# The projection of a group's values and their copy stand one unit later

## The edit

`project_v` of group g on TensorE and `copy_values` of group g on ScalarE stand in tick 4g-6 and no longer in tick 4g-7, at the same place within the tick; the order of the banks follows. No instruction is added or taken away.

```diff
@@ at_tick
-            g = attention(front(tick, -7))
+            g = attention(front(tick, -6))
             uses += [("v", g)] * (g is not None)
```

## The computation

```python
q, k, v = ln_mod(x) @ Wq + bq, ln_mod(src) @ Wk + bk, ln_mod(src) @ Wv + bv
p = softmax(einsum('bhqd,bhkd->bhqk', q, k) * D ** -0.5)
x = x + gate * (einsum('bhqk,bhkd->bqhd', p, v).reshape(B, T, H) @ Wp + bp)
```

## Baseline

| | |
|---|---|
| time, median of 3 runs (lowest to highest) | 292.2 us (290.17 to 292.95) |
| span of the profiled execution | 287.6 us |
| TensorE matmul (PE) busy | 244.8 us, 85% |
| ScalarE (ACT) busy | 219.7 us, 76% |
| VectorE (DVE) busy | 217.9 us, 76% |
| GpSimd (POOL) busy | 135.8 us, 47% |
| chain that ended last, by engine | PE 39%, ACT 23%, issue 12%, DVE 11%, POOL 9%, DMA 4% |

### Its profile

How to read it: one execution, slowest core, us unless ns; L and a number is a source line. 1 busy time by engine, 2 the same in 40 slices (tenths; PEclk the granted TensorE clock), 3 DMA queues, 4 the chain that set the end, 5 groups by cost and what they waited for, 6 DMA issues and landing times.

```text
span 287.6 us, 10124 instructions
## 1 busy us (share of the span) xinstructions
PE 244.8 (85%) x3811; PEld 171.0 (59%) x3811; DVE 217.9 (76%) x452; ACT 219.7 (76%) x399; POOL 135.8 (47%) x286
## 2 busy tenths in 40 slices
PE   1836888998898998989999899998998788887995
PEld 1523544766666666665666666676666455554865
DVE  6887886989789797887988899888997776313323
ACT  5327296897978879788798887988879688799940
POOL 8450723836336173363846738466275163420500
PEclk9975899999999999999999999999999999999999
DMA  6085965433446335452433424324244000000112
GB/s 202 10 189 145 254 139 169 134 97 100 128 131 147 101 98 132 128 132 61 109 98 82 114 56 119 98 71 115 60 113 109 10 5 6 3 2 0 36 53 59
DMA packets 34223, 27.44 MB, mean 95 GB/s; under 512 B 4904, under 2 KB 33920, under 8 KB 34176
## 3 DMA queue, kind: packets, MB, share of 16 engines
q1 hardware_dynamic: 32678, 25.54, 34.1%
q10 hardware_dynamic: 1498, 1.26, 1.9%
HBM read 6.46 MB, written 1.06 MB: 26 GB/s over the span
## 4 chain that ended last, share of the span: by engine, by line
PE 39%; ACT 23%; issue 12%; DVE 11%; POOL 9%; DMA 4%; SPq 1%; ACTq 1%; POOLq 0%; DVEq 0%
PE all_ps L469 8%; ACT probs L739 6%; PE all_ps L534 6%; ACT normed L705 6%; PE keyed_ps L520 5%; POOL parts L1117 4%; PE all_ps L576 4%; PE score_ps L495 4%; PE all_ps L565 3%; PE all_ps L557 3%; DVE rest L924 3%; DMA stack_k<-parts 3%; ACT parts L719 3%; DVE normed L909 2%; POOL parts L1115 2%
## 5 line engine op out<-in xcount | busy, mean ns | idle before, releaser
L932 DVE TENSOR_REDUCE neg_max<-score_ps 128x8 f32<-128x1024 f32 x96 | 117.3, 1222 | 18.8 <-PE score_ps L495 17.9
L739 ACT ACTIVATE probs<-keyed_ps 128x1024 f32<-128x1024 f32 x96 | 98.3, 1024 | 18.7 <-PE keyed_ps L520 14.5
L534 PE MATMUL all_ps<-probs,values 128*32 128x128 f32 x1536 | 54.4, 277 | 0.9 <-ACT probs L739 0.5
L534 PEld LDWEIGHTS all_ps<-probs,values 128*32 128x32 f32 x1536 | 37.9, 109 | 17.7 <-issue 8.9
L520 PE MATMUL keyed_ps<-stack_q,stack_k 64*128 64x128 bf16 x768 | 37.8, 217 | 6.0 <-ACT probs L739 5.6
L495 PE MATMUL score_ps<-stack_k,stack_q 62*128 62x128 bf16 x768 | 38.2, 219 | 5.5 <-DMA stack_k<-parts 1.9
L1102 POOL CAST max_parts<-neg_max 128x16 bf16<-128x16 f32 x48 | 9.8, 204 | 64.3 <-DVE neg_max L932 64.3
L495 PEld LDWEIGHTS score_ps<-stack_k,stack_q 62*128 62x128 bf16 x768 | 23.9, 95 | 16.1 <-issue 10.8
L520 PEld LDWEIGHTS keyed_ps<-stack_q,stack_k 64*128 64x128 bf16 x768 | 23.6, 94 | 16.4 <-ACT probs L739 13.8
L1085 POOL TENSOR_TENSOR rstd<-var_eps,minus_half 128x4 f32<-128x4 f32 x24 | 24.4, 1016 | 18.2 <-DVE var_eps L897 18.0
L469 PE MATMUL all_ps<-normed_t,w_qk 128*128 128x512 f32 x48 | 28.8, 694 | 0.0
(11 more groups left out here) (104 smaller groups left out, 402.1 us busy)
## 6 DMA issues: line engine op xcount, KB each, us to landing
stack_q<-parts SPq DMA_DIRECT2D x72, 128.0 KB, 2.5
stack_k<-parts SPq DMA_DIRECT2D x66, 128.0 KB, 2.8
gate<-gate_d SPq DMA_DIRECT2D x16, 128.0 KB, 3.2
stack_q<-max_rows SPq DMA_DIRECT2D x96, 4.0 KB
xs<-in_x_dram SPq DMA_DIRECT2D x4, 256.0 KB, 3.3
cs<-in_ctx_dram SPq DMA_DIRECT2D x4, 256.0 KB, 4.1
out_dram<-xs SPq DMA_DIRECT2D x8, 128.0 KB, 1.8
stack_k<-parts ACTq DMA_DIRECT2D x6, 128.0 KB, 3.6
```

Source lines behind the costliest of these rows:

```text
L534: mm = pe.matmul(ps[QUAD * a:QUAD * (a + 1), c * T:(c + 1) * T], values[:, u // PER % STACKS, u % PER * PAIRS + CP * c + a, 2 * e:2 * e + ...
L739: act.activation(probs[:, n % 3, :], keyed_ps[:, :, :].rearrange("t e n -> t (e n)"), ACT.Exp, scale=float(D) ** -0.5).then_inc(probs_read ...
L932: dve.tensor_reduce(neg_max[:, u % 2, :, CP * c:CP * (c + 1)], score_ps[:, :, :].rearrange("t e (a k) -> t e a k", k=T), AX.X, ALU.max, ne ...
```

## Measured

Slower: a run takes 1.3% more time than it did.

The changed kernel takes 295.87 us (median of 4; 294.01 to 297.41) beside 291.88 us for the kernel before: ratio 1.0126, interval 1.0071 to 1.018. That is 4.0 us slower; the interval, applied to 291.88 us, goes from 2.1 to 5.3 us. The span of the profiled execution grew from 287.6 to 292.2 us with the same 10124 instructions, and the busy time of each engine hardly moved (ACT 219.7 to 218.8 us, PE 244.8 to 245.4 us), so the time went into waits. (PE is TensorE, ACT ScalarE, DVE VectorE, POOL GpSimd.)

The account below looks back on a forecast made before the run. The prediction took the chain from the keys' projection over ACT, VectorE and GpSimd to bound the earlier unit, and ACT's copy to lengthen the later one: ten groups at about 0.5 us, 292.2 + 5 = 297.2 us, range 293.8 to 299.5.

Parts of the forecast that it names:

- The relieved unit wins nothing: Earlier unit, values' old place: taking about 1.0 us of TensorE's work out only lengthens its wait for GpSimd's split; no gain.
- TensorE's microsecond in the later unit is hidden: Values' matmuls behind the second scores, where TensorE idles 0.23 us: most of the microsecond is hidden while ACT normalises.
- The copy costs about 0.5 us a group: ACT behind attn_t: the 0.59 us copy, less overlap, lengthens the chain about 0.5 us for each of ten groups.
- The group projected in the head: The group whose values are projected ahead of the loop of units: moving its projection and copy should cost nothing.
- The bank of the copy: Later unit: TensorE's output projection waits for ACT once per group, and its bank is now the one the copy frees.
- The total of 5 us: Whole kernel: about 0.5 us for each of the ten groups projected inside the loop, 2 to 11, added to 292.2 us.
- The prediction's way to a faster kernel: Relieved unit: maxima and GpSimd's split come earlier, the 0.39 us wait goes ten times, copy absorbed: about 290 us.

## Review

### Why the prediction was right, and what it missed

The main cause: the 0.58 us copy of the values on ScalarE was moved from a place that idle time followed to one where ScalarE goes from instruction to instruction and TensorE waits for it, and each group's cycle of four units grew from 17.78 to 18.30 us (18.27 without one cycle that holds an unexplained pause). An extra ScalarE instruction of nearly the same size (0.62 us) at that place, put into the kernel before with nothing moved, gives 18.30 us a cycle and 295.82 us, beside 295.87 us for the change.

- **The relieved unit wins nothing: held.** The prediction said that the chain from the keys' projection over ScalarE, VectorE and GpSimd to the split of the maxima sets the pace there, so TensorE would just wait longer. From the keys' projection to the turning of the maxima it is 4.95 us in both kernels (137.22 to 142.17 and 140.48 to 145.43). With three of four value matmuls left out of the old place the kernel took 291.41 us (ratio 0.9975, 0.9925 to 1.0025). A detail was missed: the prediction let the wait for the split take the whole microsecond, but that wait grew only from 0.39 to 0.60 us, 0.36 us appeared ahead of the scores, for VectorE's row maxima, and the rest shows as later starts without a listed wait.
- **TensorE's microsecond in the later unit is hidden: held, behind the copy.** The prediction said that most of it is hidden while ScalarE normalises. With three of four value matmuls left out of the new place the cycles stayed at 18.26 us, so beside the whole copy it costs nothing. With the copy cut short instead, the values' matmuls themselves stand in the chain in every cycle, and the cycle is 17.88 us, 0.10 us above the kernel before: the microsecond is hidden because the copy takes longer.
- **The copy costs about 0.5 us a group: held.** Estimated from 0.59 us less an overlap; ScalarE's next instruction came 0.48 us later, and the cycle grew by 0.52 us, 0.49 without the cycle with the pause. With the copy cut to 16 of 512 columns (0.17 us) in the new place, the undisturbed cycles fell from 18.27 to 17.88 us. The group projected in the head, which the prediction put at nothing, shows no cost: at the first projections behind it the changed kernel is 0.28 us later (47.67 and 47.39), but so is the kernel with the extra instruction, where nothing differs up to there.
- **The bank of the copy: named, but not the cause.** The prediction put the output projection's wait for the bank beside the delay of the exponential. That wait is there, nine times for 2.9 us in all, and the changed kernel's chain runs through it. But the extra instruction costs as much without freeing any bank. What delays the second keyed scores is ScalarE's next exponential: they start 0.05 to 0.06 us behind its end in every cycle of both kernels (151.06 and 151.11 in one of the changed kernel). The bank's wait runs beside it and ends close to it, but adds nothing that shows: six of eight cycles of the changed kernel are 0.04 to 0.06 us shorter than with the extra instruction, which lasts 0.04 us longer than the copy. What the bank's wait would cost without the exponential's delay, no run shows.
- **The total of 5 us: near the upper end of what was measured.** Ten times 0.5 us were added whole; measured were 4.0 us (2.1 to 5.3). The profiles show 4.13 us in eight cycles, 5.15 us at the last group's keys, 5.69 us at the output projection behind the last copy (217.50 and 223.19) and 4.6 us over the span. So about a microsecond was won back behind the loop's last copy. In the profile of before, the first scores of the last group wait 0.94 us there for the transfer of the keys, and after the change no such wait shows:

```profile
225.71 0.40 PE L495 MATMUL score_ps<-stack_k,stack_q 62*128 62x128 bf16 x8 [0.94 <-DMA stack_k<-parts]
```

The sum had no term for waits of the loop's last cycle. That the later copy took this wait away isn't shown: without the three value matmuls in the old place the wait does not show either, though nothing was moved to a later place there.

The prediction's way to a faster kernel, about 290 us, let the 0.39 us wait go ten times and the copy be absorbed. By these terms it is 292.2 less 3.9, or 288.3 us; the wait grew, so nothing of it came true.

### What to carry to other kernels

Balance by unit is not balance by engine: moving a matmul with its copy moves work on two engines, and each has to be looked up at both places. The wait that ends last decides what the old place gives back (here nothing, since another chain through three engines set the pace), and at the new place the engine that runs without gaps and is waited for pays in full. Here the copy, which idle time on its engine followed, was well placed, even though the matmuls that belong to it stand in a crowded unit. What is hidden is hidden behind something: with the copy cut short, the moved matmuls came into the chain.

### What the runs showed of the hardware

- ScalarE's copy from PSUM took 0.58 us for 512 columns and 0.17 us for 16, and an instruction of 512 columns from SBUF 0.62 us; each overlaps its neighbour by about 0.10 us. From start to start the copy of 16 columns thus took only 0.06 us of ScalarE's time (149.54 to 149.60) and the whole one 0.48 us (149.28 to 149.76). The Trainium skill, page "ScalarE: Activation LUTs", section "What ACT_TABLE_LOAD costs", gives 186 ns + 0.833 ns a column for instructions with immediate scale and bias and about 93 ns of overlap; worked out from this, an estimate, it is 0.61 and 0.20 us. The overlap and the SBUF instruction (0.62 us) agree with the page, and the two copies from PSUM were about 0.03 us shorter.
- Pauses without a shown releaser differ between the profiled executions, each of another kernel: ahead of one score matmul between 121 and 123 us it is 1.33 us with the short copy, 1.50 us with three of four value matmuls left out of the old place and 0.26 us in the changed kernel. A loss of half a microsecond a group is read from the cycles more surely than from a single execution's time.
